# A constant row of two attention operands written by GpSimd memsets instead of one-row DMAs

**Profiler page.** How to read it: one execution, slowest core, us unless ns; L and a number is a source line. 1 busy time by engine, 2 the same in 40 slices (tenths; PEclk the granted TensorE clock), 3 DMA queues, 4 the chain that set the end, 5 groups by cost and what they waited for, 6 DMA issues and landing times.

```text
span 4526.2 us, 61803 instructions
## 1 busy us (share of the span) xinstructions
PE 4207.2 (93%) x20704; PEld 1937.4 (43%) x20704; DVE 3224.3 (71%) x3958; ACT 2633.0 (58%) x3261; POOL 291.8 (6%) x260
## 2 busy tenths in 40 slices
PE   6997999998899799999889979999989997999997
PEld 3443444444444444444444444444444443444434
DVE  1365899995436589999454649999934565999996
ACT  1124788883312488888231348888813134888874
POOL 0101000000400100000040010000004001000002
PEclk9899999998999999999899999999989998999998
DMA  1001100001000200000100020000010002000000
GB/s 51 1 1 42 29 15 8 15 8 35 20 1 1 61 11 15 15 8 8 35 20 1 1 64 15 8 15 8 8 35 19 0 1 64 15 8 15 11 5 19
DMA packets 76418, 80.70 MB, mean 18 GB/s; under 512 B 13009, under 2 KB 57521, under 8 KB 76081
## 3 DMA queue, kind: packets, MB, share of 16 engines
q1 hardware_dynamic: 76080, 76.40, 6.8%
HBM read 17.30 MB, written 8.39 MB: 6 GB/s over the span
## 4 chain that ended last, share of the span: by engine, by line
PE 84%; DVE 5%; SPq 4%; issue 3%; ACT 3%; DMA 1%; POOL 0%; ACTq 0%; DVEq 0%; POOLq 0%
PE ps L1457 23%; PE ps L1467 21%; PE ps L1263 11%; PE ps L1225 6%; PE ps L1640 5%; PE ps L1325 3%; PE ps L1290 3%; SPq L464 3%; PE ps L1312 3%; PE ps L1477 2%; ACT prob L694 1%; DVE mx L843 1%; PE ps L1247 1%; DVE psums L1050 1%; PE ps L1249 1%
## 5 line engine op out<-in xcount | busy, mean ns | idle before, releaser
L694 ACT ACTIVATE prob<-ps 128x1024 f32<-128x1024 f32 x2048 | 1943.6, 1032 | 357.9 <-PE ps L1457 352.5
L1050 DVE TENSOR_TENSOR psums<-psums,prob 128x2048 f32<-128x2048 f32 x704 | 1605.6, 2281 | 27.6 <-ACT prob L694 1.5
L1457 PE MATMUL ps<-qst,kst 97*128 97x512 f32 x4096 | 1202.7, 423 | 24.9 <-DMA qst<-hi 17.9
L1457 PEld LDWEIGHTS ps<-qst,kst 97*128 97x128 f32 x4096 | 704.7, 189 | 796.0 <-ACT prob L694 636.7
L1467 PE MATMUL ps<-prob,v 128*32 128x512 f32 x8192 | 1018.0, 601 | 0.0
L1263 PE MATMUL ps<-c,w 128*128 128x512 f32 x1152 | 568.5, 614 | 29.2 <-SPq L478 28.4
L631 ACT ACTIVATE prob<-ps 128x1024 f32<-128x1024 f32 x288 | 289.1, 1024 | 493.0 <-PE ps L1312 492.8
L1046 DVE TENSOR_TENSOR psums<-prob 128x2048 f32<-128x2048 f32 x160 | 366.4, 2290 | 176.2 <-ACT prob L694 176.2
L843 DVE TENSOR_REDUCE mx<-ps 128x1 f32<-128x512 f32 x448 | 302.6, 690 | 170.3 <-PE ps L1290 168.3
L1467 PEld LDWEIGHTS ps<-prob,v 128*32 128x32 f32 x8192 | 197.6, 108 | 455.2 <-issue 344.6
L1290 PE MATMUL ps<-k,q 128*128 128x512 f32 (+2 forms) x576 | 344.5, 613 | 31.5 <-DVE mx L843 20.3
(11 more groups left out here) (150 smaller groups left out, 2637.9 us busy)
## 6 DMA issues: line engine op xcount, KB each, us to landing
kst<-prob SPq DMA_DIRECT2D x192, 128.0 KB, 2.4
qst<-hi SPq DMA_DIRECT2D x256, 64.0 KB, 2.0
prob<-in_x SPq DMA_DIRECT2D x16, 512.0 KB, 6.8
qst<-lo SPq DMA_DIRECT2D x128, 64.0 KB, 2.0
out<-work SPq DMA_DIRECT2D x32, 256.0 KB, 2.3
w<-in_L_conv_W SPq DMA_DIRECT2D x4, 1152.0 KB, 9.1
w<-in_L_conv_W SPq DMA_DIRECT2D x4, 576.0 KB, 7.6
ew<-in_L_ffn_expert_w SPq DMA_DIRECT2D x1, 512.0 KB
```

The costliest lines, as they stand in the source:

```text
L694: act.activation(prob[:, kt % RING, 2 * h2:2 * h2 + 2, :], ps[:, bank:bank + 2, :], ACT.Exp, scale=float(P) ** -0.5).then_inc(s_e1, 1)
L1050: dve.tensor_tensor(group, group, prob[:, kt % RING, :, :], ALU.add).then_inc(s_sum, 1)
L1457: last = mm(ps[:, bank + i, :], kst[0:97, h, P * kt:P * kt + P], qst[0:97, c % 2, h, :], start=True, stop=True)
```

**Timings so far.**

| what | value |
|---|---|
| time, median of 3 runs | 4527.2 us (4521.17 to 4527.89) |
| profiled execution: its time, its span | 4527.89 us, 4526.2 us |
| granted TensorE clock, mean | 0.963 |
| busy: PE, DVE, ACT, POOL | 4207.2 us (93%), 3224.3 us (71%), 2633.0 us (58%), 291.8 us (6%) |
| chain that ended last, shares of the span | PE 84%, DVE 5%, SPq 4%, issue 3%, ACT 3%, DMA 1% |
| in it: SPq L464, the copies of keys into kst | 2.6% |
| PE L1457 (scores of layer 1) waiting for a DMA into qst | 17.9 us in 4 waits, longest 5.2 us |
| DVE L922 TENSOR_SCALAR (normalisation), 128x128, x256 | 336/342/348 ns (min/median/max) |
| DVE L807 TENSOR_SCALAR, 128x512, x32 | 416/420/8814 ns (min/median/max) |

**Computes.**

```
# x: (4, 64, 64, 128) f32, four images of N = 4096 tokens, C = 128
# layer 0
c1 = conv3x3(elu(x), W1) + b1
a, g = split(conv3x3(c1, W2) + b2)            # 128 -> 256 channels
c3 = a * sigmoid(g)
q, k, v = c3 @ Wq + bq, c3 @ Wk + bk, c3 @ Wv + bv       # 4, 4 and 16 wide
p = softmax of (q k^T / 4) over strictly earlier tokens
x = x + c3 + tile(p @ v, 8) @ W3 + b3
# layer 1, t = x as tokens
t = t + attention(layernorm(t), W_qkv, b_qkv, W_proj, b_proj)     # 4 heads of 32, all 4096 x 4096 scores
t = t + top2_of_8_experts(layernorm(t), router_w, router_b, expert_w, expert_b)
```

**Modification.** Row 96 of kst and qst is no longer copied by SyncE from constant rows of k0. GpSimd writes it: heads 0 to 2 of kst after its last mask of layer 0, then qst and head 3 of kst when layer 0 has stored its last block. It does so ahead of its add of the projection's bias. TensorE waits for the memsets where it waited for the DMAs, ahead of the scores of layer 1; ScalarE's wait is dropped. The semaphore of the bias add counts the memsets too, so VectorE waits for a count one higher per batch.

```diff
@@ -327,7 +327,6 @@
         s_kst = [sem(f"k_stacked{q}") for q in range(2)]
         s_bm = sem("bound_multiplied")
         s_bnd = sem("bound_ready")
-        s_row = sem("row_96_stored")
         s_flag = sem("flag_ready")
         s_bp = sem("proj_bias_added")
         s_qp = sem("q1_multiplied")
@@ -445,17 +444,6 @@
                 sp.wait_ge(s_batch, b * ENGINES + ENGINES)
                 sp.sem_inc(s_none, 1)
 
-                sp.wait_ge(s_table, b * 5 + 5)
-                sp.wait_ge(s_conv2, b * J + J)
-                for h in range(H - 1):
-                    sp.dma_start(kst[96:97, h, :].bitcast(F32),
-                                 k0[32:33, :, :].bitcast(F32).rearrange("p j n -> p (j n)")).then_inc(s_row, 16)
-                sp.wait_ge(s_t0s, b * J + J)
-                sp.dma_start(kst[96:97, H - 1, :].bitcast(F32),
-                             k0[32:33, :, :].bitcast(F32).rearrange("p j n -> p (j n)")).then_inc(s_row, 16)
-                sp.dma_start(qst[96:97, :, :, :].bitcast(F32).rearrange("p u h n -> p (u h n)"),
-                             k0[33:34, :, :].bitcast(F32).rearrange("p j n -> p (j n)")).then_inc(s_row, 16)
-
                 for g2 in range(J // 2):
                     f, at = g2 // 2, 2 * CH * (g2 % 2)
                     sp.wait_ge(s_klo, b * J + 2 * g2 + 2)
@@ -536,6 +524,16 @@
                                            compare_op=ALU.is_gt, fill=0.0, base=-P * i,
                                            channel_multiplier=-1).then_inc(s_mask0, 1)
 
+                pool.wait_ge(s_t0s, b * J + 1)
+                pool.wait_ge(s_mask0, b * (CT * J) + CT * J)
+                pool.sem_inc(s_none, 1)
+                pool.memset(kst[96:97, 0:3, :].bitcast(F32), 1.0)
+
+                pool.wait_ge(s_t0s, b * J + J)
+                pool.sem_inc(s_none, 1)
+                pool.memset(qst[96:97, :, :, :].bitcast(F32), 0.0)
+                pool.memset(kst[96:97, 3, :].bitcast(F32), 1.0).then_inc(s_bp, 1)
+                pool.wait_ge(s_bp, b * 2 + 1)
                 pool.wait_ge(s_xh, b * (2 * J) + J)
                 pool.sem_inc(s_none, 1)
                 pool.tensor_tensor(xt[:, :, :], xt[:, :, :],
@@ -658,7 +656,6 @@
                         k_high(j - 1)
                 k_high(J - 1)
                 act.wait_ge(s_q1, b * J + 1)
-                act.wait_ge(s_row, b * 80 + 80)
                 act.activation(hi[:, :], ps[:, 2, :], ACT.Identity, bias=bqkv[:, 0:1]).then_inc(s_qhi, 1)
 
                 def keep_extra(c):
@@ -974,7 +971,7 @@
                 for j in range(1, J):
                     values(j)
 
-                dve.wait_ge(s_bp, b + 1)
+                dve.wait_ge(s_bp, b * 2 + 2)
                 dve.wait_ge(s_flag, b + 1)
                 dve.sem_inc(s_none, 1)
                 small = dve.value_load(flag[0:1, 1:2].bitcast(I32), min_val=0, max_val=1 << 30)
@@ -1433,7 +1430,7 @@
                         pe.wait_ge(s_bnd, b + 1)
                         mm(ps[0:1, 7, 0:H], bound[:, 2:3], con[:, C_HEAD:C_HEAD + H], start=True, stop=True).then_inc(s_bm, 1)
                 pe.wait_ge(s_v1, b * J + J)
-                pe.wait_ge(s_row, b * 80 + 80)
+                pe.wait_ge(s_bp, b * 2 + 1)
                 pe.wait_ge(s_flag, b + 1)
                 pe.sem_inc(s_none, 1)
                 small = pe.value_load(flag[0:1, 1:2].bitcast(I32), min_val=0, max_val=1 << 30)
```

**Effect.** New time over old: 1.0068, so slower.

The changed kernel took 4557.26 us, median of 4 runs (4550.02 to 4559.42), beside 4525.45 us for the kernel before (4 runs, 4521.17 to 4527.89): ratio 1.0068, 95% interval 1.0055 to 1.0081, so 32 us slower. The forecast was 4557 us.

A forecast was written before the change was run, and what follows sets the result against it. TensorE waits for the last copies into qst, set by when SyncE's issuing starts. Normalisation held off 8.9 us a batch, 35 us for four, gives 4562 us; about 4557 us if some instructions slip between memsets; range 4519 to 4567 us.

The forecast's parts named there:

- The removed DMAs: Five one-row DMAs, the last issued at 416.32 us, 12 us before SyncE has other work: saving 0 us.
- The memsets were put at 10.5 and 7.0 us: On GpSimd, from about 409.5 to 427.2 us: 10.5 us for the first memset, 7.0 us for the other two.
- The memsets alone: GpSimd's memsets end before it has other work, so by themselves they were claimed to cost nothing.
- The collision: Memsets hold off VectorE's normalisation until 427.2 us, as a tensor_scalar took 8.81 us (median 0.42) beside a GpSimd add.
- The size, 8.9 us a batch at most: Delay of VectorE's normalisation: 427.2 - 418.3 = 8.9 us a batch, 35 us for four; less if instructions slip in.
- the 4527 us counted from: The whole kernel's time if nothing on the path moves, that is, no change.
- The start that the 8.9 us were counted from: VectorE's normalisation was said to begin at 418.33 us, inside the time of the memsets.
- the condition: If the memsets hold the normalisation off in the same way, it goes on only after 427.2 us.
- The forecast of no change, the strongest way to the other side: A memset, or tensor_scalar with per-partition scalars, does not collide: 4527 us; chance of within 0.2% given as 0.38.

**Why the prediction was right.**

The change makes the kernel 32 us slower because GpSimd's memsets run at the same time as the start of the normalisation after layer 0, which VectorE does with tensor_scalar instructions from SBUF to SBUF. The two exclude each other: eight of these instructions took 7.31 us in place of 2.14. That normalisation is on the path that ends the stretch: SyncE's first copy of keys, and TensorE's first scores behind it, came 7.7 to 8.0 us later in each of the four batches. Point by point:

- **The removed DMAs were taken as worth 0 us.** Right. Their last was issued 12 us before SyncE's next work, and with the row written by nobody (no DMAs, no memsets, scores over 96 rows in place of 97) the kernel took 4521.59 us, ratio 0.9996 (0.9986 to 1.0005) to the kernel before.
- **The memsets were put at 10.5 and 7.0 us, from the end of the masks on.** Right: 10.33, 3.55 and 3.65 us, and the last ended 422.82 - 404.17 = 18.65 us after the last two masks began, where 427.2 - 408.44 = 18.8 us had been forecast.
- **The memsets alone were taken as free.** Right: held back until the tokens were normalised, the same three memsets cost nothing (4522.41 us, ratio 1.0004, 0.9995 to 1.0014).
- **The collision was inferred from one row.** In the kernel before, one tensor_scalar had taken 8.81 us beside a GpSimd add. That a memset does the same, though it reads nothing, and that a tensor_scalar with two per-partition scalars is held off, was open, and both held: a tensor_scalar of 128x32 took 2.81 us in place of 0.18 and ended within 0.04 us of the end of the first memset, and the next eight took 7.31 us in place of 2.14. The counter-test: with these lines as scalar_tensor_tensor and the memsets unmoved, nothing waited, and the kernel took 4522.77 us, ratio 1.0003 (0.9993 to 1.0012).
- **The size, 8.9 us a batch at most and somewhat less if instructions slip through between the memsets.** The kind of slip was right, its size was not worked out: 4557 us, 30 us over the 4527 us counted from, stands for 1.4 us less a batch, without a sum, so its closeness is in part luck. What the trace shows: of the eight instructions (2.14 us by themselves) two ended within 0.15 us of the end of the second memset and two within 0.15 us of the end of the third, so half of them, 1.1 us, no longer had to run, and 8.9 - 1.1 = 7.8 us. The delay of SyncE's first copy of keys was 7.9, 7.8, 7.9 and 7.7 us in the four batches, 31.3 us in all, beside 32 us between the medians. With 7.2 us more of memsets in each batch the copy of the first batch came another 6.35 us later and the kernel took 4582.22 us, ratio 1.0129.
- **The start that the 8.9 us were counted from.** It was that of the eight tensor_scalars (418.33 us before); the 128x32 tensor_scalar at 417.23 us, which the normalisation begins with, was passed over. Held until the end of the last memset, as the condition reads, it would have made 427.2 - 417.2 = 10.0 us. It was held only until the end of the first memset (415.77 beside 415.73 us), and so added nothing.
- **The forecast of no change, the strongest way to the other side,** needed a memset or this form of tensor_scalar not to collide. Both do collide. This was the open choice, and the forecast held it to be near even: its range, 4519 to 4567 us, had room for both outcomes. So the measured time alone would not confirm the mechanism; the traces and the kernels with one thing changed do.

The Trainium skill (SBUF — State Buffer, section "Who interferes with whom") has GpSimd share a port pair with VectorE, held for a whole instruction, and says that a VectorE instruction in a two-port mode contends with GpSimd while one with two SBUF inputs contends with a GpSimd instruction "that reads SBUF", not with one that only writes it. The traces agree with the second: the form with two tensors in SBUF, beside the same memset, did not wait (0.19 us). They fit the first, as the tensor_scalar waited for the memset's end (2.81 us), but no run here shows in which mode it ran. Reading a single tensor is not enough: a reciprocal of 128x32 in the midst of the second memset took its usual 0.35 us. That it is a port which is shared is the page's account; the traces show who waits, for what form, and until when.

**What to carry to other kernels.**

Work that is moved to an idle engine must be checked against what its neighbours do at that moment: GpSimd was 94% idle, and 17.5 us of one-row memsets still cost 7.8 us of each batch, as they met tensor_scalar instructions on the path. Find in the trace one instruction that took far longer than its median beside the other engine, see which forms it happened to, and then either start the GpSimd work where VectorE runs none of these (here beside instructions that mostly read PSUM), or write VectorE's lines in a form that doesn't collide; here each of the two gave back the 32 us, to within the noise (ratios 1.0004 and 1.0003 to the kernel before, intervals up to 1.0014). And look first at what the replaced work costs: here the five DMAs were issued while their queue had nothing else to do, and taking them out without a replacement gained nothing that could be measured.

**What the runs showed of the hardware beyond what was expected.**

- The tensor_scalar form of the normalisation, which collides, is hardly faster than the scalar_tensor_tensor form, which doesn't: 343 ns and 346 ns for one of 128x128 with per-partition scalars. Each is a mean of 256, the first with no memset beside it, the second with the memsets beside some.
- A very small tensor_scalar didn't wait. With the memsets moved, the one of 1x1 ran at 454.12 us for 0.14 us in the midst of GpSimd's add from 453.76 to 462.80 us, while the 128x32 one waited for a memset. Whether the size makes the difference, and where it turns, wasn't tried.
- Where memsets followed each other directly, the VectorE instructions that had begun during one ended within 0.15 us of its end, one at the first boundary and two at each later one, and the next memset paid for it: 3.55 us and 3.65 us, beside 3.51 us where nothing met it.
- Whether a collision happens can hang on a few tenths of a microsecond. In the kernel before, the tensor_scalar of the gates in the third batch started 0.3 us after GpSimd's add and took 8.81 us; in the profile of the changed kernel the same line never took more than 0.43 us, and in the third batch it started 0.36 us ahead of the add (2359.57 and 2359.93 us). That the order of the two starts decides is read from these two cases alone.
